# Gated cross-attention with a mixture-of-experts layer: value products behind the last score tile of a unit, the value projections in the prologue, and the last copies and weight scaling on VectorE

## The edit

In each unit both value blocks now stand behind the fourth score tile, and each `scores_a` tile is issued in two halves around the `scores_b` tile. The transposes of the maxima stay behind the second tile. Both value projections and their copies stand in the prologue. After the loop the copies of the last attention outputs and of their transposes, and the scaled copies of the second expert weights, are VectorE's, and so is the whole pick of the first weights; the gelus take their input two to a bank, all `up` products of a batch come first, and the order of VectorE's work changes accordingly.

```diff
@@ ScalarE @@
-                    act_copy(oT[:, n % 2, :], (bankV if n == 6 else lastV)[:, 0:S]).then_inc(oT_ready, 1)
...
-            def pick_down(b, s, experts):
...
-                nc.scalar.activation(w2e[:, b, s, :], w2s[:, bass.ds(e * F, F)], ACT.Copy,
-                                     scale=sc[:, b, 5 + s:6 + s]).then_inc(w2e_ready, 1)
...
             def gelu(b, n):
-                act.wait_ge(up_done, 2 * FT * b + n + 1)
...
+                act.wait_ge(up_done, 2 * FT * b + (n | 1) + 1)
...
             act_copy(kT[:, 0, :], T0b[:, 0:C]).then_inc(t0_read, 1)
+            v_copy(0)
             stack_copy(1)
+            v_copy(1)
...
-                if i == 0:
-                    v_copy(1)
                 exps(i, 3)
...
-            o_copy(("Oq", 7))
-            gelu(0, 0)
-            gelu(0, 1)
-            attnT_copy(1)
-            pick_down(0, 0, experts)
...
+            for n in range(2 * FT):
+                gelu(0, n)
             h2T_copy(1)
-            gelu(0, 7)
-            experts = load_experts(1)
-            pick_up_last(experts)
             for n in range(2 * FT):
...
                 gelu(1, n)
@@ VectorE @@
+            def pick_down(b, s):
+
+                dve.wait_ge(ld_w2, 16 * PIECES)
+                nc.vector.tensor_scalar(w2e[:, b, s, :], w2s[:, bass.ds(chosen_expert[b, s] * F, F)],
+                                        sc[:, b, 5 + s:6 + s], None, ALU.mult).then_inc(w2e_ready, 1)
+
+            def last_o_copy(n):
+
+                dve.wait_ge(pv_done, n + 1)
+                dve.wait_ge(t0_filled, uses_up_to(T0_ORDER, ("O", 2)))
+                nc.vector.tensor_copy(oT[:, n % 2, :], (bankV if n == 6 else lastV)[:, 0:S]).then_inc(oT_ready, 1)
+
+            def attnT_copy(b):
+
+                dve.wait_ge(t0_filled, uses_up_to(T0_ORDER, ("attnT", b)))
+                nc.vector.tensor_copy(attnT[:, b, :], T0[:, 0:S]).then_inc(t0_read, 1)
...
+            pick_up(0, 1)
             route_top(0)
-            pick_up(0, 1)
+            last_o_copy(6)
             o_sums(("Oq", 6))
             o_norm(("Oq", 6))
+            last_o_copy(7)
             route_shares(0)
+            pick_down(0, 0)
             o_sums(("Oq", 7))
             o_norm(("Oq", 7))
+            pick_down(0, 1)
+            attnT_copy(1)
+            pick_bias(0)
+            ffn_base(0)
             residual(1)
...
             route_index(1)
+            load_experts(1)
             pick_up(1, 0)
+            pick_up(1, 1)
             route_top(1)
-            load_expert(1, 1)
             route_shares(1)
+            pick_down(1, 0)
+            pick_down(1, 1)
@@ TensorE @@
+            def scores_a_head(i, t, j):
+
+                rows = slice(j * HB, (j + 1) * HB)
+                return nc.tensor.matmul(pairA[(PAIRS * i + t) % PAIRS][:, j, :], qT[rows, i, t * P:(t + 1) * P],
+                                        kT[rows, i, :], start=True, stop=True)
...
+            pe.wait_ge(ld_wvo, 16)
+            pe.wait_ge(kf_ready, 1)
+            context_project(0, vBank, 2 * D, vp_done)
             stack(0)
             scores_a(0, 0)
             scores_a(0, 1)
             stack(1)
-            pe.wait_ge(kf_ready, 1)
-            pe.wait_ge(ld_wvo, 16)
-            context_project(0, vBank, 2 * D, vp_done)
+            pe.wait_ge(kf_ready, 2)
+            context_project(1, vBank, 2 * D, vp_done)
             scores_a(1, 0)
...
             for i in range(UNITS):
                 q, r = (i - 2) // 2, 2 * (i % 2)
+                if i + LEAD < UNITS:
+                    scores_a(i + LEAD, 0, (1,))
                 scores_b(i, 0)
                 if i + LEAD < UNITS:
-                    scores_a(i + LEAD, 0)
+                    scores_a(i + LEAD, 0, (0,))
                 if i == 0:
                     pe.wait_ge(qf_ready, 1)
                 scores_b(i, 1)
                 if i in EARLY:
                     small(EARLY[i])
-                if i == 0:
-                    context_project(1, vBank, 2 * D, vp_done)
-                if i == 1:
-                    pe.wait_ge(vx_ready, 2)
-                    fill(4)
+                if q < 0:
+                    fill(2)
+                if i + 1 < UNITS:
+                    max_stack(i + 1)
+                if i + LEAD < UNITS:
+                    scores_a(i + LEAD, 1, (1,))
+                scores_b(i, 2)
+                if i + LEAD < UNITS:
+                    scores_a(i + LEAD, 1, (0,))
+                scores_b(i, 3)
                 if q >= 0:
                     values(q, r)
-                if i + 1 < UNITS:
-                    max_stack(i + 1)
-                scores_b(i, 2)
-                if i + LEAD < UNITS:
-                    scores_a(i + LEAD, 1)
-                scores_b(i, 3)
-                if q >= 0:
                     values(q, r + 1)
                 if i in LATE:
                     small(LATE[i])
...
-            up(0, 0)
             values(QUADS - 1, 0)
             values(QUADS - 1, 1)
             small(("Oq", 6))
             values(QUADS - 1, 2)
             values(QUADS - 1, 3)
+            up(0, 0)
             up(0, 1)
...
             small(("proj", 1))
-            for n in range(3):
+            for n in range(4, 2 * FT):
+                up(0, n)
+            for n in range(5):
                 down(0, n)
-                up(0, n + 4)
             add_base(0)
             small(("h2T", 1))
-            down(0, 3)
+            down(0, 5)
             small(("router", 1))
-            up(0, 7)
-            down(0, 4)
             for t in range(QT):
-                for n in range(5, 2 * FT):
+                for n in range(6, 2 * FT):
                     down(0, n, [t])
-            for n in range(FT + AHEAD):
+            for n in range(2 * FT):
                 up(1, n)
             for n in range(FT):
                 down(1, n)
-                if n + FT + AHEAD < 2 * FT:
-                    up(1, n + FT + AHEAD)
             last_downs(1)
```

More of the change, by code:

```diff
@@ L38 @@
 GROUPS = UNITS // GROUP
-AHEAD = 4
 PIECES = 4
@@ L182, in build @@
         k_transposed, q_transposed = sem("k_transposed"), sem("q_transposed")
-        w1e_last = sem("w1e_last")
         x2_ready = sem("x2_ready")
@@ L473, in o_copy @@
                 before = O_ORDER.index(name) - 1
[L474 to L481, removed]
-                    act_copy(oT[:, n % 2, :], (bankV if n == 6 else lastV)[:, 0:S]).then_inc(oT_ready, 1)
+                act.wait_ge(pv_done, 2 * n + 2)
+                if before >= 0:
+                    act.wait_ge(t0_filled, uses_up_to(T0_ORDER, O_ORDER[before]))
+                act_copy(oT[:, :, :], bankV[:, :].rearrange("p (n s) -> p n s", n=2)).then_inc(oT_ready, 1)
             def attnT_copy(b):
@@ L492, in h2T_copy @@
                                      accum_out=hsum[:, b:b + 1]).then_inc(t0_read, 1)
[L494 to L506, removed]
-            def pick_down(b, s, experts):
-                act.wait_ge(chosen, b + 1)
-                act.wait_ge(ld_w2, 16 * PIECES)
-                e = experts[s]
-                nc.scalar.activation(w2e[:, b, s, :], w2s[:, bass.ds(e * F, F)], ACT.Copy,
-                                     scale=sc[:, b, 5 + s:6 + s]).then_inc(w2e_ready, 1)
             def gelu(b, n):
-                act.wait_ge(up_done, 2 * FT * b + n + 1)
-                if b == 1 and n == FT:
-                    act.wait_ge(w1e_last, 2)
-                elif n % FT == 0:
+                act.wait_ge(up_done, 2 * FT * b + (n | 1) + 1)
+                if n % FT == 0:
                     act.wait_ge(w1e_ready, 6 * b + 3 * (n // FT + 1))
-                nc.scalar.activation(hid[:, b, n, :], upBank[n % 4][:, 0:S], ACT.Gelu,
+                nc.scalar.activation(hid[:, b, n, :], upBank[n // 2][:, (n % 2) * S:(n % 2 + 1) * S], ACT.Gelu,
                                      bias=b1e[:, b, n // FT, n % FT:n % FT + 1]).then_inc(hid_ready, 1)
@@ L526, in _ @@
             act_copy(kT[:, 0, :], T0b[:, 0:C]).then_inc(t0_read, 1)
+            v_copy(0)
             stack_copy(1)
+            v_copy(1)
             act.wait_ge(ld_rest, 16)
             nc.scalar.activation(tg[:, :], gates, ACT.Tanh).then_inc(tanh_ready, 1)
-            v_copy(0)
             act.wait_ge(t0_filled, uses_up_to(T0_ORDER, ("bvo", 0)))
@@ L546, in _ @@
                     o_copy(("O", (i - 5) // 4))
-                if i == UNITS - 1:
-                    o_copy(("Oq", 6))
                 if LATE.get(i) == ("proj", 0):
@@ L556, in _ @@
             nc.scalar.activation(gelu_warm[:, :], half[:, 0:1], ACT.Gelu).then_inc(gelu_loaded, 1)
-            experts = load_experts(0)
-            o_copy(("Oq", 7))
-            gelu(0, 0)
-            gelu(0, 1)
-            attnT_copy(1)
-            pick_down(0, 0, experts)
[L563 to L568, removed]
+            for n in range(2 * FT):
+                gelu(0, n)
             h2T_copy(1)
-            gelu(0, 7)
-            experts = load_experts(1)
```

(41 more changed lines are left out.)

## What the kernel has to compute

```python
def xattn(query, key, value, Wq, bq, Wk, bk, Wv, bv, Wo, bo):   # 16 heads of 8
    q = _split_heads(query @ Wq.T + bq)
    k = _split_heads(key @ Wk.T + bk)
    v = _split_heads(value @ Wv.T + bv)
    attn = jax.nn.softmax(jnp.einsum('bhqd,bhkd->bhqk', q, k) / sqrt(8), axis=-1)
    out = jnp.einsum('bhqk,bhkd->bhqd', attn, v)
    return merge_heads(out) @ Wo.T + bo

def ffn(x):                                   # x (2, 256, 128), 8 experts of 512, top 2
    rw = jax.nn.softmax(x.mean(axis=1) @ Wr + br, axis=-1)     # one choice for each batch
    tk_w, tk_i = jax.lax.top_k(rw, 2)
    tk_w = jax.nn.softmax(tk_w, axis=-1)
    h = gelu(x @ W1[e] + b1[e])               # for the two chosen experts
    out = sum(tk_w[e] * (h @ W2[e] + b2[e]))
    return layernorm(out + x) * gamma + beta

x = x + tanh(g_xattn) * xattn(layernorm(x), ctx, ctx, ...)     # x (2, 256, 128), ctx (2, 512, 128)
x = x + tanh(g_ffn) * ffn(layernorm(x))
```

## Baseline

| | before |
|---|---|
| measured times, us | 90.84, 91.71, 92.26 (median 91.71) |
| profiled execution: time, span, us | 91.14, 89.3 |
| TensorE (PE) busy | 77.9 us, 87% of the span |
| VectorE (DVE) busy | 67.0 us, 75% |
| ScalarE (ACT) busy | 56.2 us, 63% |
| GpSimd (POOL) busy | 44.4 us, 50% |
| chain that ended last: PE, DVE, ACT, issue | 61%, 15%, 8%, 7% |
| exponentials, L465, 64 times | 35.0 us |
| row maxima, L667, 32 times | 38.3 us |
| granted TensorE clock in all 40 slices | 0.9 or more |

### Its profile

The page is one execution under the profiler, slowest core; times in us unless marked ns, Lnnn a source line. Parts: engine busy times, 40 slices in busy tenths (PEclk is TensorE's granted clock), DMA queues, the critical chain, the costliest instruction groups (busy, mean ns, idle before and its releaser), DMA issues.

```text
span 89.3 us, 2088 instructions
## 1 busy us (share of the span) xinstructions
PE 77.9 (87%) x697; PEld 42.1 (47%) x697; DVE 67.0 (75%) x165; ACT 56.2 (63%) x115; POOL 44.4 (50%) x116
## 2 busy tenths in 40 slices
PE   4959579978799999999999999779999998999920
PEld 1238455444244343533435343234334796989920
DVE  3388579997899999899998879964843382557681
ACT  0054445656977779587795788696964773399200
POOL 6670888857276775657744640437120060721340
PEclk9999999999999999999999999999999999999999
DMA  1887999576606237062298970000000000000001
GB/s 32 280 287 169 356 366 198 117 150 91 123 0 117 59 57 123 11 117 59 41 95 229 398 301 7 0 0 0 0 7 0 0 0 0 0 4 4 29 29 59
DMA packets 14090, 8.74 MB, mean 98 GB/s; under 512 B 11648, under 2 KB 12672, under 8 KB 14080
## 3 DMA queue, kind: packets, MB, share of 16 engines
q1 hardware_dynamic: 13504, 8.02, 36.8%
q10 hardware_dynamic: 576, 0.60, 2.0%
HBM read 5.60 MB, written 0.26 MB: 66 GB/s over the span
## 4 chain that ended last, share of the span: by engine, by line
PE 61%; DVE 15%; ACT 8%; issue 7%; DMA 3%; POOL 1%; POOLq 1%; DVEq 0%; ACTq 0%
PE bankV L994 12%; PE bankB L982 11%; PE T L906 8%; PE pairA L957 7%; PE pairA L1040 4%; DVE nmax L667 4%; ACT pr L465 3%; DMA xs<-x_in 3%; PE bankV L893 3%; PE pairA L994 2%; DVE stats L594 2%; PE bankB L1040 2%; PE pairA L1055 2%; ACT oT L427 2%; DVE h L610 2%
## 5 line engine op out<-in xcount | busy, mean ns | idle before, releaser
L465 ACT ACTIVATE pr<-bankB 128x512 f32<-128x512 f32 x64 | 35.0, 597 | 10.2 <-PE bankB L982 9.7
L667 DVE TENSOR_REDUCE nmax<-pairA 128x2 f32<-128x1024 f32 x32 | 38.3, 1222 | 2.8 <-PE pairA L957 2.1
L982 PE MATMUL bankB<-qB,kT 64*128 64x256 bf16 x128 | 21.0, 272 | 1.6 <-ACT pr L465 1.4
L994 PE MATMUL bankV<-pr,vx 128*9 128x256 f32 x224 | 17.3, 381 | 0.4 <-ACT oT L427 0.4
L957 PE MATMUL pairA<-kT,qT 64*128 64x512 bf16 x64 | 16.6, 379 | 0.8 <-ACT kT L427 0.8
L982 PEld LDWEIGHTS bankB<-qB,kT 64*128 64x128 bf16 x128 | 7.1, 94 | 11.8 <-issue 3.5
L321 POOL TENSOR_TENSOR rstd<-veps,half 128x2 f32<-128x2 f32 (+1 forms) x8 | 5.0, 629 | 13.3 <-DVE veps L605 8.2
L345 POOL CAST qst<-nmax 128x4 bf16<-128x4 f32 x14 | 2.8, 202 | 15.6 <-DVE nmax L667 15.6
L1040 PE MATMUL pairA<-h2T,w1e 128*128 128x256 f32 x24 | 6.7, 388 | 0.0
L994 PEld LDWEIGHTS bankV<-pr,vx 128*9 128x9 f32 x224 | 3.4, 88 | 6.1 <-issue 5.9
L522 ACT ACTIVATE pr<-pairA,b1e 128x256 f32<-128x256 f32 x12 | 5.2, 467 | 0.8 <-PE pairA L1040 0.8
(11 more groups left out here) (155 smaller groups left out, 132.3 us busy)
## 6 DMA issues: line engine op xcount, KB each, us to landing
w1s<-w_in SPq DMA_DIRECT2D x4, 512.0 KB, 6.2
w2s<-w_in SPq DMA_DIRECT2D x4, 512.0 KB, 5.5
cT<-ctx_in SPq DMA_DIRECT2D x2, 256.0 KB, 4.4
w<-w_in ACTq DMA_DIRECT2D x2, 128.0 KB, 3.0
xs<-x_in SPq DMA_DIRECT2D x1, 256.0 KB, 3.0
out_dram<-yo SPq DMA_DIRECT2D x4, 64.0 KB, 1.5
row<-rows_in ACTq DMA_DIRECT2D x1, 197.0 KB, 3.6
row<-rows_in ACTq DMA_DIRECT2D x1, 128.0 KB, 4.4
```

The source lines that it names most:

```text
L465: nc.scalar.activation(pr[:, q % 2, (i % 2) * 2 + j, 2 * half_:2 * half_ + 2, :], bankB[k % 2][:, :].rearrange("p (t s) -> p t s", t=2), A ...
L667: nc.vector.reduce_max(nmax[:, i, t, :], pairA[c % PAIRS][:, :, :], axis=AX.X, negate=True).then_inc(a_read, 1)
L982: last = nc.tensor.matmul(bankB[c % 2][:, t * S:(t + 1) * S], kT[rows, i, kt * P:(kt + 1) * P], qB[rows, i % RING, :], start=True, stop=True)
L994: last = nc.tensor.matmul(bank[32 * n:32 * n + DK + 1, first:first + S], vx[:, b * KT + kt, 4 * quad + n, :], pr[:, q % 2, n, kt, :], star ...
```

## A guess before measuring

TensorE bounds the loop at 2.71 us a unit; the change makes it a 2.84 us ring through ScalarE's exponentials. Terms 1.6 + 1.0 + 0.3 - 0.4 - 0.4 - 0.4 give 1.7: 91.7 to about 93.4, likeliest 93.3, range 91.2 to 95.0 us.

## Timing with the edit

Slower: a run takes 6.1% more time than it did.

The changed kernel takes 97.25 us (median of four, 96.4 to 97.61) against 91.88 us (90.84 to 92.26): a ratio of 1.061, 95% interval 1.049 to 1.074. It is slower, and 2.25 us beyond the top of the forecast range.

The account below looks back on a forecast made before the run.

Parts of the forecast that it names:

- a ring of 2.84 us a unit: Attention loop: first tile to exponential 0.43, two exponentials of 0.56, fourth tile to values 0.31, two value blocks 0.98 us.
- "just under": Attention loop: VectorE's two maxima and copy, about 2.65 us a unit, stay just below the 2.84 us unit time.
- The loop's loss: Attention loop: 0.13 us more per unit over some 12 regular units, 1.6 us in all.
- the earlier copy of the attention outputs as a gain of twice 0.2 us: Units 6 and 10: the copy no longer holds the value block, saving 0.2 us each time.
- Value projections out of unit 0, a gain of 0.4: Unit 0: the second value projection and its copy leave it, saving about 0.4 us.
- Interleaved score heads give nothing: Attention loop: no gain from interleaving, as score blocks of both kinds already start side by side.
- First product up out of the way of the last values, a gain of 0.4: End of the loop: the first expert product leaves the front of the last values, saving 0.4 us.
- Five products down and four up ahead of the second transposes, 1 us: Tail: 1.3 us more TensorE work against 0.28 us idle; transposes and second batch's routing about 1 us later.
- the scaled weight copies had a term, 0.3: Tail: VectorE takes these copies into the chain before the last normalisation, costing 0.3 us.
- The faster alternative: Loop at nearly 2.5 us a unit, shorter ScalarE tail, ending at 89.3 us; faster by over 2% had chance 0.13.

## Review

### Why the prediction was wrong in size, and where it was right

The main cause of the slowdown is the place of the value products. With them at the end of each unit, TensorE has too little to do while ScalarE works through the two exponentials that the fourth score tile waits for. That edit alone, in the kernel before, took it from 91.83 to 94.94 us and the loop from 47.88 to 51.02 us; undoing it alone in the changed kernel shortened the loop from 50.37 to 46.73 us. The second cause is the new order and the new owner of the work behind the loop: with that alone put back in the changed kernel, it took 94.78 us against 97.25, and that stretch 25.1 us against 27.06.

- *Direction and mechanism in the loop: right.* The forecast was a ring of 2.84 us a unit from first tile to exponential, two exponentials, fourth tile, two value blocks. The unit measured 2.88 us (0.44, 1.12, 0.02, 0.31, 0.99), 0.17 over the 2.71 before, in place of 0.13. In the changed kernel, halving the row maxima left six units at 18.07 us against 18.06, so VectorE does not set it; halving the exponentials brought them to 17.12, both together to 15.61. What was not seen is how close the next limit lies, the maxima with GpSimd's columns and the transposes: with the exponentials halved two regular units still took 5.56 to 5.70 us against 5.76. VectorE's work alone was put at 2.65 us, "just under"; its ring through GpSimd and TensorE is 0.03 to 0.10 us under the other.
- *The loop's loss was mis-sized: 1.6 us less a gain of 0.4 forecast, 3.5 measured over units 2 to 15.* The five regular units lost 0.85 us in all. The four units with the output transposes and first projection lost 1.29, the last four with the first batch's normalisation and routing 1.01, unit 2 0.34. Taken apart, 13 units at 0.17 us are 2.2, unit 2 is 0.34, and the inserted work costs 0.94 more than before on top of regular units. A regular unit's loss, sized too small, was taken for all. The rows show one such case: before, the unit after the four transposes took 2.48 us and won back 0.23; now it takes 2.89 and wins back nothing. For units 10 to 15 this is argued and not shown.
- *The step that failed outright: the earlier copy of the attention outputs as a gain of twice 0.2 us.* The copy was to hold the value block no longer. It did not leave the path: it is on ScalarE ahead of the unit's first exponential, which now came 0.63 us after the first tile in place of 0.44, and the fourth tile came 0.18 us later than in a regular unit, where before the value block had waited 0.19. The four transposes behind the values took 0.59 us on top (37.34 to 37.93). So units 6 and 7 took 0.78 us more than two regular ones, against 0.49 before: a loss, and no gain.
- *Value projections out of unit 0, a gain of 0.4: right in sign, too small.* Units 0 and 1 together took 5.71 us against 6.71; with the value blocks' move alone they took 6.49, so 0.22 of it is that move's.
- *Interleaved score heads give nothing: right.* With the heads whole again in the changed kernel regular units took 2.87 us and the kernel 97.76 against 97.25.
- *First product up out of the way of the last values, a gain of 0.4: it came and was lost again.* The last values began 0.26 us after the loop in place of 0.75, 0.49 sooner. But behind them two products up instead of one now stood ahead of the transposes of the attention outputs, and from the end of the loop to the end of the second projection it took 6.33 us against 6.41, 0.1 less.
- *Five products down and four up ahead of the second transposes, 1 us: right in kind, too large.* From the end of the projection to the transposes it took 4.24 us against 3.52, 0.7 more; counted from the end of the loop they came 0.64 us later. With three products down there, one between them and the router's product and two behind it, they came 0.75 us earlier again and the rest shrank by 0.7.
- *Left out: 1.4 us behind the transposes, of which only the scaled weight copies had a term, 0.3.* VectorE now loads both expert numbers into registers ahead of the first weight copy, 1.48 us from index to copy against 0.87, and TensorE, out of other work, waited 1.85 us. And VectorE scales both second weights ahead of the first batch's last normalisation: the products down waited for it, and the final statistics began 0.34 us after their products, behind the first batch's last work in VectorE's queue, where before they had followed at once. From the first product up of the second batch to the end it took 12.31 us against 11.49.

The faster alternative, a loop at TensorE's reduced work of 2.5 us, needs the exponentials out of the way: only with both exponentials and maxima halved did a unit fall to 2.46 us. The terms came to 1.7 us, and the span grew by 5.0. The 3.3 us between them are 2.3 in units 2 to 15 (3.5 against 1.2) and 1.1 behind the loop (2.0 against 0.9), less 0.6 more won in units 0 and 1, and 0.5 by which the loop began later, which no run ties to the change: with the value blocks moved alone and the prologue as before, it began 1.1 us later than before.

### What to carry to other kernels

With two buffers between TensorE and ScalarE, put work that needs neither between the second and the third tile: it is paid for by the exponentials' time, and at the end of the unit it is not. When a ring loses its slack, cost every inserted piece at its full time, not only the regular units. When serial work moves to another engine, follow that engine's queue to the end of the kernel, and ask of each product placed ahead of a short critical one what hangs on it.

### What the runs showed of the hardware that was not expected

TensorE's clock can fall after a stand, and not always after the same one. With the value blocks back and the rest changed, TensorE stood 1.85 us for the chosen weights, and the granted clock was 0.50 from 80 to 83 us of the span (1.2 in place of 2.4 GHz): twelve records of products up took 4.54 us against 2.86. In the changed kernel the same stand of 1.85 us was followed by a granted clock of 1.00 until 91 us. The length of the loop does not explain it: with the row maxima halved the loop was as long as the changed kernel's, the products up began within 0.1 us of the same time (81.93 against 81.99) after the same stand, and the clock was 0.50 from 82 to 84 us, the twelve records 4.31 us. What makes the difference is open. The Trainium skill (TensorE: Matmul & The Clock Gate, "What's actually happening") says that the array's clock passes a gate whose ratio follows how busy TensorE has lately been. The clock of 0.50 after the stand agrees with it; the changed kernel's 1.00 after the same stand shows that the stand's length alone does not decide it.

The fall was not all of what a shorter loop lost behind it. Of 3.64 us won in the loop by putting the value blocks back, 1.9 were left in the span: 1.0 went with the clock, and 0.7 were lost before it, since VectorE reached the copy of the attention outputs too late and TensorE waited 0.57 us for it.

Two value blocks in a row took 0.98 us to the next product, one alone 0.55 to 0.62, so blocks of one kind kept together save 0.1 to 0.3 us a pair on TensorE; here that saving was smaller than the wait it made.
